# One order of work for the attention pass: every engine's queue, the PSUM banks and the DMA queue rearranged

### What is the reference?

```python
x = x + 0.5 * slot_ffn(layernorm(x))
x = x + attention(layernorm(x))          # the pass that the change rearranges
x = x + 0.5 * slot_ffn(layernorm(x))

def attention(x):
    q, k, v = l2(x @ Wq), l2(x @ Wk), x @ Wv          # (batch, seq, 16, 32)
    a, b = sigmoid(x @ Wa + ba), sigmoid(x @ Wb + bb)
    for t in range(seq):                               # state: (batch, 16, 32, 32)
        pred = state^T k_t
        state = a_t * state + k_t (b_t * (v_t - pred))^T
        y_t = state^T q_t
    return (rmsnorm(y) * g_norm * silu(x @ Wg)) @ Wo
```

### Which lines change?

No product, sum or transfer is added or removed. The lists of the five engines are written anew (with their first and last steps), nearly all PSUM places move, and the waits that guard banks follow. The parts below are those of the banks, the DMA queue, TensorE and GpSimd in the steady step; the lists of ScalarE and VectorE change in the same manner (not shown). On VectorE the three rounds `invert(q, 4, 7)` now stand right behind `invert(q, 1, 4)`, and `reading` and `state` of the other batch stand further behind in the inversion.

```diff
@@ PSUM places
-        ffn_at = [banks(3, 1), banks(2, 1)]
-        xT_at = [banks(1, 1), banks(5, 1)]
-        k_at = [banks(7, 1), banks(2, 1)]
-        q_at = [banks(3, 1), banks(0, 1)]
-        va_at = [banks(6, 1), banks(0, 1)]
-        rxT_at = [banks(0, 1), banks(4, 1)]
-        y_at = [banks(5, 2), banks(6, 2)]
-        gram_at = [[banks(3, 1), banks(4, 1)], [banks(1, 1), banks(5, 1)]]
-        uw_at = [[banks(5, 1), banks(6, 1)], [banks(7, 1), banks(6, 1)]]
-        gq_at = [[banks(1, 1), banks(3, 1)], [banks(2, 1), banks(0, 1)]]
+        ffn_at = [banks(0, 1), banks(5, 1)]
+        xT_at = [banks(4, 1), banks(5, 1)]
+        k_at = [banks(7, 1), banks(5, 1)]
+        q_at = [banks(0, 1), banks(4, 1)]
+        va_at = [banks(1, 1), banks(4, 1)]
+        rxT_at = [banks(2, 1), banks(0, 1)]
+        y_at = [banks(6, 2), banks(6, 2)]
+        gram_at = [[banks(0, 1), banks(3, 1)], [banks(2, 1), banks(4, 1)]]
+        uw_at = [[banks(5, 1), banks(6, 1)], [banks(0, 1), banks(5, 1)]]
+        gq_at = [[banks(2, 1), banks(3, 1)], [banks(0, 1), banks(5, 1)]]
...
@@ the DMA queue, steady step
             def step_sp(o, p, q, r, s):
-                inverse_in(r, 0)
-                load_first(p, 0)
-                inverse_in(r, 1)
-                coupling_out(q, 0)
-                coupling_out(q, 1)
-                load_first(p, 1)
-                coupling_in(q)
                 store_second(r, 0)
                 hold(q, 0)
                 store_second(r, 1)
+                load_first(p, 1)
+                store_alpha(s)
                 hold(q, 1)
+                inverse_out(q)
                 load_alpha(o)
-                inverse_out(q)
-                store_alpha(s)
+                inverse_in(q, 0)
+                inverse_in(q, 1)
+                load_first(o, 0)
+                coupling_out(p, 0)
+                coupling_out(p, 1)
+                coupling_in(p)
@@ TensorE, steady step
             def step_pe(o, p, q, r, s):
-                proj_q(q, 1, 1)
-                apply_gy(r, 0, 2)
-                apply_gy(r, 0, 3)
-                proj_q(q, 1, 2)
-                chain(r, 0, 0)
-                proj_q(q, 1, 3)
                 chain(r, 0, 1)
-                gram(q, 0, 0)
-                gram(q, 0, 1)
                 dec(q, 0)
                 chain(r, 0, 2)
                 chain(r, 0, 3)
                 gram(q, 0, 2)
+                gram(q, 0, 3)
                 dec(q, 1)
-                qe_T(r, 1, 0)
-                gram(q, 0, 3)
-                qe_T(r, 1, 1)
+                out_proj(r, 0, 0)
                 gram(q, 1, 0)
                 gram(q, 1, 1)
                 gram(q, 1, 2)
                 gram(q, 1, 3)
-                out_proj(r, 0, 0)
                 out_proj(r, 0, 1)
+                out_proj(r, 0, 2)
+                proj_g(q, 1, 0)
                 apply_uw(r, 1, 0)
                 apply_uw(r, 1, 1)
                 apply_uw(r, 1, 2)
                 apply_uw(r, 1, 3)
                 y_norm(r, 0)
-                out_proj(r, 0, 2)
                 out_proj(r, 0, 3)
+                qe_T(r, 1, 0)
+                qe_T(r, 1, 1)
                 apply_gy(r, 1, 0)
+                proj_g(q, 1, 1)
+                proj_g(q, 1, 2)
                 apply_gy(r, 1, 1)
                 slots(s)
                 apply_gy(r, 1, 2)
                 apply_gy(r, 1, 3)
-                proj_g(q, 1, 0)
+                cum(q)
                 ffn(p)
                 chain(r, 1, 0)
-                last_xT(r, 0)
+                proj_g(q, 0, 0)
                 chain(r, 1, 1)
-                chain(r, 1, 2)
-                alpha_T(s)
-                proj_g(q, 1, 1)
-                proj_g(q, 0, 0)
-                chain(r, 1, 3)
-                cum(q)
                 proj_g(q, 0, 1)
                 proj_g(q, 0, 2)
-                proj_g(q, 1, 2)
+                chain(r, 1, 2)
+                chain(r, 1, 3)
+                last_xT(r, 0)
                 proj_g(q, 0, 3)
                 out_proj(r, 1, 0)
                 out_proj(r, 1, 1)
                 out_proj(r, 1, 2)
+                proj_g(q, 1, 3)
+                first_xT(p, 0)
                 y_norm(r, 1)
                 out_proj(r, 1, 3)
-                first_xT(p, 0)
-                proj_g(q, 1, 3)
+                proj_vb(q, 1, 0)
                 hidden(r, 0, 0)
+                alpha_T(s)
+                hidden(r, 0, 1)
                 proj_k(p, 0, 0)
-                hidden(r, 0, 1)
+                proj_vb(q, 1, 1)
                 proj_k(p, 0, 1)
-                proj_vb(q, 1, 0)
+                proj_va(p, 0, 0)
+                proj_vb(p, 0, 0)
+                logits(r, 0)
                 proj_k(p, 0, 2)
-                proj_vb(q, 1, 1)
+                last_xT(r, 1)
+                proj_vb(p, 0, 1)
+                proj_k(p, 0, 3)
                 proj_q(p, 0, 0)
-                last_xT(r, 1)
-                proj_k(p, 0, 3)
-                proj_q(p, 0, 1)
-                logits(r, 0)
                 hidden(r, 1, 0)
                 hidden(r, 1, 1)
+                proj_q(p, 0, 1)
+                first_xT(p, 1)
                 proj_q(p, 0, 2)
-                proj_va(p, 0, 0)
                 proj_q(p, 0, 3)
+                logits(r, 1)
                 qe_T(q, 0, 0)
-                logits(r, 1)
-                proj_vb(p, 0, 0)
-                first_xT(p, 1)
+                proj_va(p, 1, 0)
                 proj_va(p, 0, 1)
-                proj_va(p, 1, 0)
                 proj_va(p, 1, 1)
-                proj_k(p, 1, 0)
-                proj_vb(p, 0, 1)
-                proj_k(p, 1, 1)
                 apply_uw(q, 0, 0)
                 apply_uw(q, 0, 1)
                 apply_uw(q, 0, 2)
                 apply_uw(q, 0, 3)
+                proj_k(p, 1, 0)
+                proj_k(p, 1, 1)
                 qe_T(q, 0, 1)
-                proj_k(p, 1, 2)
                 apply_gy(q, 0, 0)
                 apply_gy(q, 0, 1)
+                proj_k(p, 1, 2)
                 proj_k(p, 1, 3)
                 proj_q(p, 1, 0)
+                apply_gy(q, 0, 2)
+                apply_gy(q, 0, 3)
+                proj_q(p, 1, 1)
+                proj_q(p, 1, 2)
+                proj_q(p, 1, 3)
+                chain(q, 0, 0)
+                gram(p, 0, 0)
+                gram(p, 0, 1)
@@ GpSimd, steady step
             def step_pool(o, p, q, r, s):
-                beta_mask(q, 0)
-                query_decayed(r, 1)
-                beta_mask(q, 1)
-                decay_rows(q, 0)
-                decay_rows(q, 1)
-                key_power(q, 1)
-                query_power(q, 1)
-                decay_mask(q, 0)
                 decay_mask(q, 1)
                 y_pairs(r, 0)
                 y_power(r, 0)
+                chunk_decay(r, 1)
                 last_rstd(r, 0)
                 first_rstd(p, 0)
                 y_pairs(r, 1)
                 y_power(r, 1)
+                alpha_sums(s)
+                key_decayed(q, 0)
+                last_rstd(r, 1)
+                first_rstd(p, 1)
+                key_decayed(q, 1)
                 query_decayed(q, 0)
-                last_rstd(r, 1)
-                alpha_sums(s)
                 key_written(q, 0)
-                chunk_decay(q, 0)
-                key_decayed(q, 0)
-                key_decayed(q, 1)
-                slot_add(s)
-                first_rstd(p, 1)
                 key_power(p, 0)
                 key_written(q, 1)
                 query_power(p, 0)
-                chunk_decay(q, 1)
+                slot_add(s)
+                beta_mask(p, 0)
+                decay_rows(p, 0)
+                decay_rows(p, 1)
+                chunk_decay(q, 0)
+                key_power(p, 1)
+                query_decayed(q, 1)
+                query_power(p, 1)
+                decay_mask(p, 0)
+                beta_mask(p, 1)
```

More of the change, by code:

```diff
@@ L841, in first_xT @@
                 if b == 0:
-                    free((n - 3, (aT, n - 3 + NT)), (n - 1, (T["pt"][1], nth(n - 1, 0))))
+                    free((n - 1, (T["pt"][1], nth(n - 1, 1))))
                 else:
-                    free((n - 1, (S["gate"], both(n - 1, 0))))
+                    free((n, (S["x1"], both(n, 1))))
                 transpose_to(xT_at[b], xn[b]).then_inc(S["xT_ps"], 1)
@@ L858, in proj_k @@
                     else:
-                        free((n - 2, (S["top"], both(n - 2 + NT, 1))), (n, (S["x1"], both(n, 1))))
+                        free((n - 1, (T["uw"][0], nth(n - 1, 0))), (n, (S["xnT"], both(n, 1))))
                 last = project(b, W_K, D, k_at[b], (part,))
@@ L867, in proj_q @@
                     if b == 0:
-                        free((n - 2, (S["x2"], both(n - 2, 1))), (n, (S["x1"], both(n, 0))))
+                        free((n - 2, (S["rxnT"], both(n - 2 + NT, 1))), (n, (S["x1"], both(n, 0))))
                     else:
@@ L878, in proj_va @@
                     if b == 0:
```

(45 more changed lines are left out.)

727 lines of the change are left out of this document (356 added, 371 removed).

### What did one profiled run look like?

How to read it: one execution, slowest core, us unless ns; L and a number is a source line. 1 busy time by engine, 2 the same in 40 slices (tenths; PEclk the granted TensorE clock), 3 DMA queues, 4 the chain that set the end, 5 groups by cost and what they waited for, 6 DMA issues and landing times.

```text
span 2948.5 us, 117181 instructions
## 1 busy us (share of the span) xinstructions
PE 2647.2 (90%) x51052; PEld 1874.3 (64%) x51052; DVE 1922.8 (65%) x5306; ACT 1046.8 (36%) x1962; POOL 1341.0 (45%) x1767
## 2 busy tenths in 40 slices
PE   7999689999898999999989999999989899999857
PEld 5787466666666666666666666666666666666643
DVE  6777466666666666666666666666666666666636
ACT  5777223333333333332333333333333333333320
POOL 2222345555554555554545555555554444455420
PEclk9999899999999999999999999999999999999988
DMA  7352122221122222221222222222212221222278
GB/s 235 95 162 65 38 53 61 61 58 48 49 59 61 62 61 62 61 61 44 61 57 58 62 61 62 62 58 60 51 44 61 61 62 54 55 57 61 53 240 313
DMA packets 365965, 224.78 MB, mean 76 GB/s; under 512 B 277584, under 2 KB 294032, under 8 KB 365456
## 3 DMA queue, kind: packets, MB, share of 16 engines
q1 hardware_dynamic: 356240, 200.51, 24.2%
q10 hardware_dynamic: 9216, 16.78, 1.5%
HBM read 125.49 MB, written 74.97 MB: 68 GB/s over the span
## 4 chain that ended last, share of the span: by engine, by line
PE 47%; DVE 26%; issue 16%; POOL 8%; ACT 1%; DMA 1%; SPq 1%; DVEq 0%; POOLq 0%; ACTq 0%
DVE blk L2585 8%; DVE blk L2583 7%; PE psum L849 7%; PE psum L1029 5%; POOL sm L2020 4%; PE psum L946 4%; PE psum L1048 4%; PE psum L1016 4%; PE psum L906 3%; PE psum L1009 3%; PE psum L970 2%; PE psum L927 2%; PE psum L753 2%; PE psum L989 2%; PE psum L836 1%
## 5 line engine op out<-in xcount | busy, mean ns | idle before, releaser
L849 PE MATMUL psum<-w_all,xnT 128*128 128x512 f32 (+2 forms) x2048 | 740.1, 500 | 0.9 <-ACT xnT L1671 0.7
L2020 POOL TENSOR_TENSOR sm<-sm,half 128x1 f32<-128x1 f32 (+1 forms) x384 | 534.1, 1391 | 318.7 <-ACT sm L1715 302.7
L849 PEld LDWEIGHTS psum<-w_all,xnT 128*128 128x128 f32 x2048 | 364.7, 191 | 164.6 <-issue 114.0
L2583 DVE TENSOR_TENSOR blk<-blk 128x30 f32<-128x30 f32 (+14 forms) x960 | 381.5, 397 | 109.4 <-issue 85.0
L2585 DVE TENSOR_TENSOR blk<-blk 128x30 f32<-128x30 f32 (+14 forms) x960 | 386.3, 402 | 33.0
L906 PE MATMUL psum<-xnT,w_all 128*128 128x128 f32 x2048 | 278.8, 293 | 15.9 <-DVE pk L2570 13.1
L906 PEld LDWEIGHTS psum<-xnT,w_all 128*128 128x128 f32 x2048 | 260.1, 205 | 23.7 <-issue 21.3
L1048 PE MATMUL psum<-w_out,gate 128*128 128x512 f32 x512 | 250.1, 612 | 1.5 <-DVE gate L2607 1.0
L1029 PEld LDWEIGHTS psum<-qg,st 32*32 32x32 f32 x8192 | 130.7, 108 | 162.8 <-DVE st L2602 95.4
L2052 POOL TENSOR_SCALAR sm<-sm 128x1 f32<-128x1 f32 x64 | 14.4, 226 | 470.6 <-DVE sm L2490 470.6
L1016 PE MATMUL psum<-pk,uw 32*32 32x64 f32 x8192 | 164.3, 237 | 55.6 <-issue 55.4
(11 more groups left out here) (278 smaller groups left out, 4660.3 us busy)
## 6 DMA issues: line engine op xcount, KB each, us to landing
blk<-n_scratch SPq DMA_DIRECT2D x64, 512.0 KB, 4.2
xin<-in_L_attn_x_dram SPq DMA_DIRECT2D x96, 256.0 KB, 3.8
n_scratch<-nn SPq DMA_DIRECT2D x64, 256.0 KB, 4.0
xh<-xc SPq DMA_DIRECT2D x64, 256.0 KB, 2.3
e_scratch<-blk SPq DMA_DIRECT2D x32, 512.0 KB, 2.6
E<-e_scratch SPq DMA_DIRECT2D x64, 256.0 KB, 3.6
x_scratch<-xh SPq DMA_DIRECT2D x62, 256.0 KB, 2.9
rxn<-in_L_attn_x_dram SPq DMA_DIRECT2D x32, 256.0 KB, 2.8
```

The lines of the kernel that those rows point to most:

```text
L849: last = mm(dst, xnT[b][:, k * P:(k + 1) * P], w_all[:, k * WK + at:k * WK + at + n], start=(k == 0), stop=(k == KC - 1))
L2020: return g.tensor_tensor(dst, a, half[:, 0:n], ALU.pow)
L2583: own(tt(o, Y[:, 0:rows, s_:s_ + 1].to_broadcast([P, rows, cols]), N[:, s_:s_ + 1, s_ + 1:CH].to_broadcast([P, rows, cols]), ALU.mult))
```

### What were the times without the change?

| what | before |
|---|---|
| time, median of 3 | 2959.34 us (2953.97 to 2962.84) |
| the profiled execution's own time | 2950.98 us |
| its span in the trace | 2948.5 us |
| TensorE matmul busy | 2647.2 us (90%) |
| TensorE weight load busy | 1874.3 us (64%) |
| VectorE busy | 1922.8 us (65%) |
| ScalarE busy | 1046.8 us (36%) |
| GpSimd busy | 1341.0 us (45%) |
| mean granted clock of TensorE | 0.96 of full speed |

### What was predicted before the run?

TensorE was taken to bound the attention pass; stall 3.2 plus slow clock 2 made 5.2 us a step, 145 us over 28 steps. About two thirds, 3.4 us a step or 95 us, gave 2864 us, range 2790 to 2965 us.

### Did it help?

Faster: a run takes 5.7% less time than it did.

| | before | after |
|---|---|---|
| time, median of 4 | 2960.11 us (2953.97 to 2962.84) | 2788.77 us (2779.95 to 2804.0) |
| profiled execution, its span | 2948.5 us | 2777.7 us |
| TensorE matmul busy | 2647.2 us (90%) | 2591.8 us (93%) |
| VectorE busy | 1922.8 us | 1857.1 us |
| mean granted clock | 0.96 | 0.97 |

The ratio is 0.9429, with a 95% interval of 0.9385 to 0.9474: faster by 171 us. From the second inversion to the last, 30 steps apart, the trace shows 2343.3 us before and 2179.0 us after, 78.1 and 72.6 us a step. So 164 us of the gain lie in the attention pass, 5.5 us a step: TensorE's idle time fell from 6.4 to 2.9 us a step and its busy time, part of it at the half clock, from 71.7 to 69.7 us.

What follows compares the result with a forecast made beforehand.

Steps and rivals of the forecast that it cites:

- the stall and its half clock: In apply_gy of batch 1: TensorE stops on issue 3.2 us a step, then clock at 0.50 costs some 2 us more.
- The wait for xn: TensorE's wait for xn, 1.3 us a step, may shrink as VectorE's and GpSimd's queues were ordered anew; no gain priced.
- the priced term: Stall in apply_gy of batch 1 plus slow clock, 5.2 us a step; about two thirds won, 3.4 us a step, 95 us.
- TensorE bounds the attention pass: TensorE is busy about nine tenths of the attention pass, its work unchanged; only its idle and slow time can be won.
- gate pieces between the short products: Two of four gate pieces and an output piece between apply_gy's short products let the triangle land beside larger ones; 3.4 us a step.
- GpSimd and VectorE called off the path, but for the inversion: GpSimd's and VectorE's other work is off the path; only the inversion, which sets when E arrives, is on it; no size.
- The strongest way to the other side: Stall moves to other short products; batches sharing two y banks wait 1 us a step: 28 us more, 2987 us; slower: 0.22.

### Why was the prediction right in its direction and too small?

The change was forecast to win 95 us, by a shorter stall of TensorE in the short 32x32 products while the triangular matrices are loaded, and by less time at the half clock behind it. It won 171 us, from 2960.11 to 2788.77 us.

**Main cause.** TensorE lost less time in each step: less to stalls in the runs of short 32x32 products, in which its instructions arrive late, and to the half clock behind them (a granted clock of 0.50), and less to waits on other engines. A step of the attention pass fell from 78.1 to 72.6 us, and TensorE's own row accounts for the 5.5 us: stall on issue 2.6 (3.8 to 1.2), busy time 2.0 (71.7 to 69.7), of which the half clock is worth about 1.3, and waits on other engines 0.9. Of these waits, 1.3 us for the normalised rows of the next tile (xn) and 0.4 us for its scaled queries (qs) are gone, and 0.8 us for the slot sums has come. Over 30 steps this is 164 of the 171 us. Crowding by the load of the triangular matrices explains about a third of the gain: with both kernels' loads cut to 4 of 128 lanes the new lists still won 111 us (2871.81 against 2760.31 us), the other two thirds. In the traces of these two, 1.4 us a step are stall on issue, 1.1 are busy time and about 1.0 is waits on other engines.

**The step that failed: the sum had one term, the stall and its half clock, and put TensorE's waits on other engines at nothing.** The wait for xn, 1.3 us a step, was named without a price and went wholly. The wait for qs, 0.4 us a step, was not named; it was for a PSUM bank that two tensors shared, and the new places took it away. Against them stands the new wait of 0.8 us for the bank of the slot sums. Net these waits gave 0.9 us a step. A further 0.7 us a step of busy time, beyond the half clock, was won without any product taken out; what it was stays open. Together 1.6 us a step, some 48 us over 30 steps, is most of what the forecast lacked. The rest is the priced term, 3.9 instead of 3.4 us a step and over 30 instead of 28 steps, and 7 us outside these steps.

**"TensorE bounds the attention pass", read from nine tenths of busy time: nearly right, but not by that reading.** Busy time does not tell what sets a step. The chain of work that ended last was TensorE's for 47%, VectorE's for 26% and GpSimd's for 8%: it ran from the short products of batch 1 over the normalisation of y to VectorE, where the second half of the triangle's inversion stood behind it in the same queue, then over the next tile's queries back to TensorE. But this way round was hardly longer than TensorE's own queue. TensorE waited at its end for 1.7 us of 78.1, and that is about what shortening it alone could give. After the change 84% of the chain is TensorE's own work. In steps with the loads cut and no stall they last 70.4 us, of which TensorE is busy for 68.5 us.

**The stall on issue and the half clock behind it: mechanism right, its size near.** The forecast won 3.4 of 5.2 us a step here. Between 500 and 2500 us the stall fell from 3.8 to 1.2 us a step. The mean clock of 30 steps rose from 0.972 to 0.988, which is 4.4 against 1.8 us a step at half speed, worth half of the difference, 1.3 us. Together 3.9 us. That TensorE's instructions arrive late is in the trace: in all 52 stalls between 500 and 2500 us it went on 1.16 to 1.67 us after the end of a 16 KB packet of the instruction queue, and in the step with the stall of 3.95 us no such packet came from 1672 to 1678 us, under the load. That transfers share in it is shown without any change to TensorE's order: with the second copy of the triangle made on the chip the kernel took 2920.49 instead of 2955.34 us, and with the loads cut the longest stall fell from 4.9 to 2.4 us and the clock rose to 0.995. By the Trainium skill, TensorE: Matmul & The Clock Gate, section "HAM oscillation — how this bites in real kernels", a kernel with gaps in TensorE's work falls back to the half rate and pays for it in the products behind. This case's trace agrees: inside a gap of 3.95 us, by 1680 us, the granted clock went to 0.50, and gate products behind it took 2.08 us for eight records against 1.95 us for sixteen.

**The means named for it, gate pieces between the short products: wrong.** In the kernel before, two gate pieces put between the short products took 0.9 us a step off the stall and brought a new wait for a PSUM bank of 1.1 us that one of them had covered; the time fell by 0.3%. In the kernel after, two gate pieces taken out from there again raise the stall from 1.2 to 2.4 us a step, but the time stays (2788.12 us), because they now cover the wait for the bank of the slot sums (0.8 us a step). The place of the transfers in the DMA queue is worth little too: 0.25% alone, and nothing clear of the spread when undone.

**GpSimd and VectorE called off the path, but for the inversion: no time was priced for it.** GpSimd's long products stretched the inversion's rounds, 1.09 instead of 0.36 us for 198 columns, 122 us over the kernel; but by TensorE's waits for xn and qs the inversion can have cost at most 1.7 us a step. The new GpSimd list alone made the kernel before slower, 3040.42 us, since it makes the decayed queries of batch 0 too late for the old order of TensorE (2.5 us a step).

**The strongest way to the other side**, the two batches in the same PSUM banks for y waiting for each other, did not come: no such wait is in TensorE's list of waits after.

**Left open.** How the 111 us divide between the new order of TensorE, the new PSUM places, GpSimd's products off the inversion and the new place of the second sum in it was not separated: neither the banks alone nor GpSimd's lists undone in the kernel after were run. A piece put ahead of the transposes of batch 1, where TensorE waits for xn, was not run either.

### What carries over to other kernels?

Neither the busy share nor the chain of waits gives the price of a change. An engine at 90% busy can be on the chain for 47% of the time, and yet the way round through the others cost it only 1.7 us of a step of 78. The sum that closes is that engine's own row: the difference in busy time and in idle time by what ended it. A piece moved ahead to cover one stall uncovers the wait that it stood before, so look what it covers now. One engine's new list alone can be slower (here 2.8%), since the queues of the others were ordered for the old one. To size a suspected crowding, cut the transfer in both kernels: what stays between them is not the crowding. And where a wait on issue has no semaphore behind it, look at the packets of the instruction queue.

### What was not expected of the hardware?

- Stalls on issue of up to 4.9 us came in runs of short products under the triangle's load, and they outlast the transfers: in the step shown the DMA share was 0.30 from 1678 to 1679 us and 0.00 from then on, and TensorE went on at 1681.14 us. It did so 1.2 us after an instruction packet of 16 KB had ended, and 1.16 to 1.67 us after one in all 52 stalls.
- With nearly no triangle to load, stalls of 1 to 2 us stay in the same short products, 2.5 us a step over all in the old order and 1.1 us in the new one. There too TensorE goes on 1.13 to 1.61 us after an instruction packet (67 of 67 stalls in the old order).
- A VectorE round that began under a GpSimd product waited for its end: four instructions of the rounds between 1707 and 1715 us took 1.06 to 1.26 us, where after the change free ones of their sizes took 0.32 to 0.36 us.
